# Causal attention scores from high and low float16 parts of queries and keys

## What was changed

The sum of the two rotated products goes into a ring of three float32 tiles, `qk_sum`. ScalarE copies it to a float16 tile (the high part), VectorE subtracts that from the sum into another float16 tile (the low part), and TensorE adds up three float16 products for each head in place of one float32 product.

```diff
+    NQS = 3
...
-        qk = [many("q", 2, [P, HC, QUAD * S]), many("k", 2, [P, HC, QUAD * S])]
+        qk_sum = many("qk_sum", NQS, [P, QUAD * S])
+        qkh = [many(f"{a}h", 2, [P, HC, QUAD * S], F16) for a in "qk"]
+        qkl = [many(f"{a}l", 2, [P, HC, QUAD * S], F16) for a in "qk"]
...
                 if b == 0 and g % 2 == 0:
-                    pe.wait_ge(s_qk, PIECES * n + 4 * g + 8)
+                    pe.wait_ge(s_ql, PIECES * n + 4 * g + 8)
...
-                    mm = nc.tensor.matmul(out[:, j * P:(j + 1) * P], qk[0][n % 2][r, c, b * S:(b + 1) * S],
-                                          qk[1][n % 2][r, c, b * S:(b + 1) * S], start=False, stop=True,
-                                          skip_group_check=True)
+                    o, at = out[:, j * P:(j + 1) * P], slice(b * S, (b + 1) * S)
+                    qh, ql, kh, kl = (t[n % 2][r, c, at] for t in (qkh[0], qkl[0], qkh[1], qkl[1]))
+                    nc.tensor.matmul(o, ql, kh, start=False, stop=False, skip_group_check=True)
+                    nc.tensor.matmul(o, qh, kl, start=False, stop=False, skip_group_check=True)
+                    mm = nc.tensor.matmul(o, qh, kh, start=False, stop=True, skip_group_check=True)
...
+            def qk_high(f):
+                n, c, a = f // PIECES, f % PIECES // 2, f % 2
+                act.wait_ge(s_qk, f + 1)
+                wait(act, s_S, 16 * (n - 2) + (14 if c < 4 else 16))
+                nc.scalar.copy(qkh[a][n % 2][:, c, :], qk_sum[f % NQS][:]).then_inc(s_qh, 1)
...
                     exps(t + 2)
+                if 0 <= t + AHEAD - 2 < NF:
+                    qk_high(t + AHEAD - 2)
...
-                wait(pool, s_S, 16 * (n - 2) + (14 if c < 4 else 16))
-                nc.gpsimd.tensor_tensor(qk[a][n % 2][:, c, :], straight[i][:], swapped[i][:], ALU.add).then_inc(s_qk, 1)
+                wait(pool, s_ql, f - NQS + 1)
+                nc.gpsimd.tensor_tensor(qk_sum[f % NQS][:], straight[i][:], swapped[i][:], ALU.add).then_inc(s_qk, 1)
...
+            def qk_low(f):
+                n, c, a = f // PIECES, f % PIECES // 2, f % 2
+                dve.wait_ge(s_qh, f + 1)
+                nc.vector.tensor_tensor(qkl[a][n % 2][:, c, :], qk_sum[f % NQS][:], qkh[a][n % 2][:, c, :], ALU.subtract)\
+                    .then_inc(s_ql, 1)
...
                     rotate(t + AHEAD)
+                if 0 <= t + AHEAD - 3 < NF:
+                    qk_low(t + AHEAD - 3)
```

More of the change, by code:

```diff
@@ L1135, in own_attention_pass @@
         s_prj, s_sin, s_rot, s_qk = sem("proj_ps"), sem("crossed"), sem("rotated"), sem("qk_sum")
+        s_qh, s_ql = sem("qk_high"), sem("qk_low")
         s_swap = [sem(f"swapped{i}") for i in range(NR)]
```

## The computation

```python
q = (x @ wq.T + bq).reshape(B, S, H, DK).transpose(0, 2, 1, 3)
k = (x @ wk.T + bk).reshape(B, S, H, DK).transpose(0, 2, 1, 3)
v = (x @ wv.T + bv).reshape(B, S, H, DV).transpose(0, 2, 1, 3)
q, k = _rope(q, k)
scores = jnp.einsum('bhqd,bhkd->bhqk', q, k)
scores = jnp.where(causal[None, None], -jnp.inf, scores)
attn = jax.nn.softmax(scores / math.sqrt(DK), axis=-1)
out = jnp.einsum('bhqk,bhkd->bhqd', attn, v)
return out.transpose(0, 2, 1, 3).reshape(B, S, H * DV) @ wo.T + bo
```

## Baseline

| what | value |
|---|---|
| time, median of 3 runs | 1625.73 us (1624.54 to 1629.11) |
| profiled execution, its time / its span | 1625.29 us / 1623.2 us |
| mean granted TensorE clock | 0.916 of full speed |
| float32 score matmuls (L1263) | 1024 records, 147.9 us busy, from 47.0 to 541.6 us |
| row maxima (L1466, VectorE) | 128 x 685 ns |
| exponentials (L1368, ScalarE) | 512 x 374 ns, and 512 reads of the sum x 213 ns |
| additions into q and k (L1417, GpSimd) | 128 x 1.27 us |
| normalising (L1409, GpSimd) | 128 x 1.04 us |

### Profiler output for the unedited kernel

How to read it: one execution, slowest core, us unless ns; L and a number is a source line. 1 busy time by engine, 2 the same in 40 slices (tenths; PEclk the granted TensorE clock), 3 DMA queues, 4 the chain that set the end, 5 groups by cost and what they waited for, 6 DMA issues and landing times. The chain is left out here.

```text
span 1623.2 us, 37523 instructions
## 1 busy us (share of the span) xinstructions
PE 1308.4 (81%) x12507; PEld 914.0 (56%) x12507; DVE 1037.1 (64%) x2456; ACT 848.8 (52%) x2421; POOL 951.3 (59%) x1144
## 2 busy tenths in 40 slices
PE   5999999999999689888777649990347999897590
PEld 2566666667667445555444439990333656564490
DVE  5666666666663267777876546664366888886473
ACT  2565656566667456566553324442324767665253
POOL 3766656666664576668778735554136446566264
PEclk9999999999999889999898869995677999999695
DMA  5333334343110232222110112226323122210333
GB/s 182 138 140 138 141 138 147 131 146 121 72 69 17 54 79 49 59 52 70 49 39 31 33 54 78 72 57 169 97 73 90 53 56 66 58 31 11 103 102 109
DMA packets 172127, 136.85 MB, mean 84 GB/s; under 512 B 62166, under 2 KB 132101, under 8 KB 171939
## 3 DMA queue, kind: packets, MB, share of 16 engines
q1 hardware_dynamic: 165284, 122.51, 24.6%
q0 software_dynamic: 6656, 11.94, 2.2%
HBM read 47.63 MB, written 46.55 MB: 58 GB/s over the span
## 5 line engine op out<-in xcount | busy, mean ns | idle before, releaser
L1409 POOL TENSOR_TENSOR own_pn<-own_p,own_recip 128x512 f32<-128x512 f32 x128 | 133.0, 1039 | 183.6 <-DVE own_recip L1460 183.5
L848 DVE TENSOR_REDUCE cross_negmax<-cross_scores 128x4 f32<-128x512 f32 x256 | 175.2, 685 | 73.7 <-PE cross_scores L487 71.7
L608 ACT ACTIVATE cross_pt<-cross_scoresT 128x512 f32<-128x512 f32 x256 | 152.2, 595 | 72.5 <-PE cross_scoresT L498 71.6
L1368 ACT ACTIVATE own_p<-own_scores,own_negmax 128x128 f32<-128x128 f32 x512 | 181.7, 374 | 5.2 <-DVE own_negmax L1466 5.2
L497 PE MATMUL cross_scoresT<-cross_identb,cross_less 128*128 128x128 bf16 x1024 | 145.8, 223 | 31.7 <-POOL cross_less L720 24.9
L1361 ACT COPY own_pt<-own_turned 128x512 f32<-128x512 f32 x128 | 74.9, 585 | 168.9 <-PE own_turned L1272 168.9
L602 ACT ACTIVATE cross_high<-cross_proj,cross_low_bias,cross_low_rows 128x512 f16<-128x512 f32 x128 | 99.4, 777 | 99.9 <-PE cross_proj L398 98.6
L1263 PE MATMUL own_scores<-own_k,own_q 64*128 64x128 f32 x1024 | 147.9, 285 | 0.0
L498 PE MATMUL cross_scoresT<-cross_q,cross_kblock 128*128 128x128 f16 x1024 | 145.4, 222 | 0.0
L1263 PEld LDWEIGHTS own_scores<-own_k,own_q 64*128 64x128 f32 x1024 | 123.4, 187 | 32.6 <-issue 32.6
L720 POOL TENSOR_TENSOR cross_less<-cross_addmask,cross_negmax 128x512 bf16<-128x512 bf16 x128 | 132.8, 1053 | 11.1 <-DVE cross_negmax L848 6.5
(11 more groups left out here) (331 smaller groups left out, 3915.9 us busy)
## 6 DMA issues: line engine op xcount, KB each, us to landing
own_swapped<-own_crossed SPq DMA_DIRECT2D x256, 128.0 KB, 2.0
slots<-own_unused SPq DMA_DIRECT2D x76, 260.0 KB, 2.3
cross_kblock<-cross_krows SPq DMA_DIRECT2D x256, 32.0 KB, 1.9
cross_wstage<-in_mix_w SPq DMA_DIRECT2D x32, 256.0 KB, 2.9
mix0x_xg<-slots SPq DMA_DIRECT2D x40, 130.0 KB, 2.3
cross_cin<-in_ctx SPq DMA_DIRECT2D x16, 256.0 KB, 2.9
cross_xin<-after SPq DMA_DIRECT2D x16, 256.0 KB, 3.5
mix0x_got<-results SPq DMA_DIRECT2D x16, 256.0 KB, 3.5
```

The source lines that it names most:

```text
L608: nc.scalar.activation(pt[u % 3][:], stp[u % 2][:], ACT.Exp, scale=scale).then_inc(s_exp, 1)
L848: nc.vector.tensor_reduce(negmax[u % NB][:], scp[u % 2][:].rearrange("p (h t) -> p h t", h=HU), AX.X, ALU.max, negate=True).then_inc(s_max, 1)
L1368: ins = nc.scalar.activation(p[i][:, j, :], scp[i][:, j * P:(j + 1) * P], ACT.Exp, scale=1.0, bias=negmax[i][:, j:j + 1], accum_out=total[ ...
L1409: nc.gpsimd.tensor_tensor(pn[i][:], p[i][:], recip[i][:].unsqueeze(2).to_broadcast([P, HU, P]), ALU.mult)\
```

## Measured

New time over old: 0.984, so faster.

The changed kernel takes 1601.2 us in the median of four runs (1595.2 to 1606.1), against 1625.6 us before. The ratio is 0.984, with a 95% interval of 0.981 to 0.988: faster by 1.6%. The profiled execution took 1604.2 us, its span is 1602.1 us, 21.1 us less than the 1623.2 of before.

The account below looks back on a forecast made before the run. The prediction took TensorE to bound the kernel from the first scores to the last projected pieces (busy 436 of 441 us) and summed 1626 - 55 (score saving) + 17 (waits) + 7 (ramp) = 1595 us, range 1574 to 1618.

Parts of the forecast that it names:

- The saving on TensorE: Mask and score groups: twelve float16 matmuls replace the float32 scores, 0.43 us less a unit, 55 us over 128 units.
- the tail's share: Work behind the middle stage: its part of the 55 us saving; the 1645 us case put the tail 9 us less.
- The allowance for VectorE and ScalarE: Middle stage: copy and subtraction fit at 90% and 86% busy, but waits on each other add 17 us.
- The ramp: Before the first scores, where VectorE paces the pieces: added subtractions cost 7 us more after idle time takes a part.
- The 12 us of added work: Before the first scores: some 18 subtractions on VectorE, 12 us, of which idle time takes a part.
- strongest way to a slower kernel: Subtraction 0.93 us beside GpSimd, half of VectorE's 161 us waiting stays, stage 462 us: 1645 us; slower at all: chance 0.09.
- the 0.69 of the sum: VectorE, per projected piece: one added subtraction of about 0.69 us, raising its busy time in the stage to 356 us.

## Afterwards

### Why the prediction was right

The forecast was 1595 us with a range of 1574 to 1618; 1601.2 us was measured. The main cause of the measured gain is the one forecast: TensorE bounds the middle stage of the self-attention, 436 of 441 us busy before, and its group of causal mask and scores, done once a slot, became 0.32 us shorter, 1.41 to 1.09 us. Over the 110 slots of that stage this is 35 us, of which 31.0 came out (441.1 to 410.1). With the float32 scores put back and the copy and the subtraction left in, the kernel took 1636.4 us, 35 us more than the changed one. With the subtraction cut to one column and twelve matmuls kept, the stage took 405.1 us, 36.0 less than before, which is what the shorter group alone gives.

Three terms were mis-sized. That the sum came within 6 us is partly luck: it had about 14 us too much saving and about 12 us too much allowance for waits.

- The saving on TensorE was put at 0.43 us a unit and 55 us in all; it was 0.32 and 41 us at most. The spacing of 0.055 us was right: cutting eight of twelve matmuls took 0.44 us off the group. The step that was off set the float32 group, measured up to the start of the next group and so with its edge, against twelve spacings without an edge. In the changed kernel, from the last score to the projection it is 0.15 us and not 0.055. Part of the tail's share was also never paid out. In the last 18 units the group is shorter by the same 0.32 us, 6 us, but the tail lost only 2.5, from 57.9 to 55.4, and with eight more matmuls of each unit removed it still took 54.8. TensorE, busy all through the tail before, now waits there for ScalarE's copies of the attended values: 1.7 us in the changed kernel, 8.3 with only four score matmuls. So its work is no longer the only limit there; which chain is, was not isolated.
- The allowance for VectorE and ScalarE, full to 90% and 86% in a fixed order, was 17 us. In the stage it was 5 us: 410.1 us with the whole subtraction, 405.1 us with one column of it. And 4.0 of these 5 fall in the first ten slots (36.5 us against 32.4), right behind the ramp, with one wait of 3.0 us for a subtraction; from the 21st score group to the 110th the two kernels are 1.1 us apart (333.3 and 332.2). So VectorE, though 91% busy and with a subtraction of about 1.0 us in the mean of the stage and not 0.69, hardly held up TensorE, which in the whole stage waited 3.7 us more for VectorE's results than before. The program makes the pieces many slots ahead of the scores that use them, which fits this; no run changed that distance. A full engine off the path did not cost what its fullness suggested.
- The ramp was put at 7 us and was 8.7. The 12 us of added work in it were right by luck: 18 subtractions of 0.69 us were assumed, and 13 started before the first scores, at 1.05 in the mean. VectorE's busy time rose by 12.0 us (22.5 to 34.4), and its idle time took in 3.2 of them. The collisions with GpSimd are worth about half of the 8.7: with an operation of the same size but one SBUF input, at most 0.68 us every time, the first scores came 4.6 us earlier (51.1 us for 55.7, against 47.0 before). The other 4.1 us were not split up; they hold the new operation itself, 0.60 us from its start to the next in VectorE's order, the copy on ScalarE ahead of it, and a lower clock.

The forecast's strongest way to a slower kernel, half of VectorE's waiting kept and the stage at 462 us, did not happen. Its price for the subtraction, 0.93 us, was nearer the truth than the 0.69 of the sum, which came from a stretch in which GpSimd did no elementwise work beside it: it only issued DMAs, and 14 of the 16 subtractions there kept 0.68 us during such an instruction. What it had wrong is that half of VectorE's old waits would stay: its wait for the exponentials ahead of the reciprocals fell from 73 to 10 us (in the windows 50 to 480 us), so the new work moved into time that had been waiting.

Where the kernel stands now: the slot is 3.73 us; with the subtraction cut to one column it is 3.68, the pace of TensorE's own work; and with only four score matmuls a unit it is 3.61, with VectorE 96% busy. Taking 0.44 us a unit off TensorE alone was worth 0.12 us a slot, and VectorE left little room for more.

### What to carry to other kernels

Price a group of matmuls from the start of its first to the start of whatever follows it, on both sides of a comparison, edges included; here one edge, 0.10 us behind the group, took a quarter of a saving of 0.43 that was read from spacings. When the stage is bound by one engine and the added work goes to engines that wait for it, first ask whether they run ahead of it: here even 91% busy then cost little, 5 us of 410, and most of the price, 8.7 us, was paid in the ramp, where VectorE's work paced the pieces. An elementwise step on VectorE with both inputs in SBUF is to be priced by its rows beside a busy GpSimd, not by its shortest row.

### What the runs showed of the hardware

- VectorE's subtraction with two SBUF inputs and GpSimd's elementwise operations shut each other out. The subtraction takes 0.68 us alone and up to 1.72 under GpSimd, and when it starts during a GpSimd operation it ends 0.54 to 0.56 us after that operation (118 of 120). Its one-column form takes 0.15 and up to 1.25 us, and ends 0.01 to 0.03 us after GpSimd's operation. It goes both ways: GpSimd's addition of an epsilon to one column, 0.22 us before, has a median of 0.66 us in the changed kernel, and 0.22 again when VectorE's operation has one SBUF input:

```profile
L1428 POOL TENSOR_SCALAR own_veps<-own_mv x32: 216/222/235, 80.5 to 553.1; 128x1 f32<-128x1 f32 x32
```

```profile
L1442 POOL TENSOR_SCALAR own_veps<-own_mv x32: 221/662/672, 89.2 to 528.2; 128x1 f32<-128x1 f32 x32
```

  (the first row is of the kernel before, the second of the changed one, by line.) The Trainium skill, "SBUF — State Buffer", section "Who interferes with whom", says that a VectorE instruction with two SBUF inputs contends with a GpSimd instruction that reads SBUF, and that the later one stands until the earlier has ended. By that rule, the traces agree, in the wait of whole operations and in the steady 0.73 to 0.75 us of the multiplications that read PSUM and one SBUF tensor.
- The edges of the score group. The score matmuls use 64 rows of the array, their neighbours 128, and at either change about 0.10 us is lost. The last lines of TensorE's timeline above say what it goes with. Between float16 projections of 512 columns and float32 transposes of 128, all 128 x 128 (304.20 after 303.99, 304.64 after four times 0.11), nothing is lost, though type, length and output change. At the step to the values, which use 64 columns of the array, 305.38 after 305.07, it is 0.31 us for 0.22. This holds in all the steady units of both kernels: every change between 128 x 128, 64 x 128 and 128 x 64 adds 0.09 to 0.10 us, and none of the changes of type or length alone adds any. Where float32 follows such a change, its first interval is longer too: 0.21 us and not 0.11 between the first two of the eight records of the float32 scores, in every unit, where the first two float16 ones start 0.07 apart. So the 0.32 us that the change saved hold about 0.10 us of this kind; by spacings alone, eight of 0.112 us against twelve of 0.056, it would have been 0.22. The Trainium skill, "TensorEngine Tiling (Array Packing)", section "Key Properties", says that a change of the tiling mode drains the engine. The traces are in keeping with it; that the lost time is a drain they do not show, and no run here changed the rows and left the rest alone.
- The clock in the ramp. Behind a wait of 2.08 us for VectorE, the 512-column matmuls start 0.43 us apart (41.35, 41.78) in place of 0.22, and the granted clock from 40.9 to 43.5 us is 0.50, the level of 1.2 GHz and not 2.4; the mean granted clock of the ramp is 0.91, where it was 1.00 before. With the float32 scores put back it was 0.86. How much of the longer ramp this made was not separated from VectorE's pace.

```profile
40.95 0.61 PE L1241 MATMUL own_proj<-own_xl,own_wqh 128*128 128x512 f16 x1 [2.08 <-DVE own_straight L1490]
41.35 0.63 PE L1242 MATMUL own_proj<-own_xh,own_wql 128*128 128x512 f16 x1
41.78 0.63 PE L1243 MATMUL own_proj<-own_xh,own_wqh 128*128 128x512 f16 x1
```
